# Six transformer layers on eight cores: both masks ahead of the scores, the end of the first stage in pieces, new lists of pieces

## The chip, the cores and the metric

The kernel runs on the 8 cores of one Trainium2 chip. Each core has TensorE (PE: matmuls and transposes; its weight loads are PEld), VectorE (DVE), ScalarE (ACT), GpSimd (POOL) and SyncE (SP), which here only issues DMAs. ScalarE issues a few DMAs too. The metric is the device time in microseconds of the slowest core; less is better. The cores don't talk to each other, and all run the same program.

## The reference

```python
x = layernorm(x + causal_attention(x))            # (4, 1024, 128), one head of 128
for i in range(6):
    x = attn_layer(shift_tokens(x), Wqkv[i], q_scale[i], k_scale[i], Wo[i]) + x
    x = ffn_layer(shift_tokens(x), g[i], b[i], W1[i], b1[i], W2[i], b2[i]) + x
return layernorm(x0 + x)                          # x0: the input of the six layers
```

`attn_layer` has 16 heads of 64. q and k are normalised per head (l2), scaled, and rotated; windows of 32 queries look at their own 32 keys and at the 32 before, under a mask; softmax, times v, times `Wo`. `ffn_layer` normalises over the features, multiplies by `W1`, gates with gelu, and multiplies by `W2`. `shift_tokens` takes the upper half of the features from the token before.

## The kernel before

Two cores share a sequence. Each computes 640 tokens: 5 tiles of 128 in each of 6 layers, so 30 tiles T = 0 to 29 (`ALL`), with T = 5l + i. The feed-forward part goes in 3 chunks of a layer (2, 2 and 1 tiles), 18 in all.

The first stage (the one-head attention) is written out engine by engine. Its end is one function on each engine, `rest_of_first`. Then each engine has one loop `for s in STEPS` with a list of pieces, `at_tile(s - offset, piece)`: a piece runs for tile T at step T + offset, in the order of the list. So offsets and places in the list together fix one order of instructions on each engine, and nothing else does: the engines wait for each other by semaphores. No engine reorders around a wait. Steps in which a piece has nothing to do emit nothing, so the absolute offsets are of no account, only the order that comes out.

The order for one tile on PE is: `project_k` and `project_q` (L625 to L627, three matmuls to a product), `turn_k`, `weigh` of the tile before (L686), `turn_q` (transposes, all at L604), `scores(T, 0)`, `turn_o(T-1)` twice, `scores(T, 1)`, `lower(T, 0)` (L676), `outputs(T-1)` (L695), `values` (the v product), `lower(T, 1)`. In 3 of 5 tiles the parts `up` (L729 to L731) of a chunk stand before `scores(T, 0)` (0 and 1) and after `scores(T, 1)` (2). `scores(T, j)` first writes the mask into bank 4 + j by a matmul with a bf16 identity (L661, 128 x 512), then adds 32 small matmuls (L665, 32 columns of weights each). Banks 4 and 5 are free once `share(T-1)` on DVE has read them (L1128).

On DVE a tile is: `scale_k` (L1101), `total`, `inverse`, `rotate_k` (L1051, L1055), `share` (L1128), `rotate_q`, `top(T, 0)` (L1106, needs `scores(T, 0)`), `sum_k` (L1083), `top(T, 1)`, `floor_k`, `sum_q`, `add_x` (L1133, needs `outputs`), the low part `xs_lo` of the next input (`fetch`, L1031, L1032), `centre` (L1146), and more. On POOL: `add_k`, `add_q`, `norm_k` (L472), `squares`, `deviation`, `norm_q` (L477), `scale_q` (L490), and splits of weights. ACT copies what PE turned (L846, L886), squares (L863, L868), rounds weights (L332), makes the high part of the input (`fetch`, L836, L837), and issues the loads of `wo` (L313, `next_wo`) and of the feed-forward weights (`next_ff`). There is one buffer `wo`: the load for layer l+1 waits until `outputs` of the last tile of layer l is done, and `outputs` of the next tile waits for it. SP moves v into `vbd` with 16 DMAs a tile (L407) and loads the weights and the table `rot`, which DVE scales at L345.

Of the kernel before, what the change touches and what calls it, by code (L numbers as in the profile page):

```python
# [56 lines left out]
def build(nc, t):  # L57
    ctx = ExitStack()
    with ctx:
# [135 lines left out]
        STEPS = range(-3, ALL + 123)  # L195
# [182 lines left out]
        with nc.Block() as block:  # L378
# [50 lines left out]
            def _(pool):  # L429
# [78 lines left out]

                for s in STEPS:
                    at_tile(s - 81, add_k)  # L510
                    at_weights(s - 82, split_weights, W1_PIECE)
                    if s == -3:
                        rest_of_first()
                    at_tile(s - 81, add_q)
                    at_tile(s - 81, norm_k)
                    at_chunk(s - 80, squares)
                    at_chunk(s - 80, deviation)
                    at_tile(s - 81, norm_q)
                    at_tile(s - 81, scale_q)
                    at_weights(s - 80, split_weights, V_PIECE)  # L520
                    at_chunk(s - 94, last_deviation)
                    at_weights(s - 81, split_weights, K_PIECE)
                    at_weights(s - 81, split_weights, Q_PIECE)

            @block.tensor
            def _(pe):
# [125 lines left out]

                def scores(T, j):

                    o = T % SLOTS * P
                    take(pe, 4 + j, (exp_done, 2 * T + j + 1))
# [3 lines left out]
                    mask = maskw[:, 0:512] if T % TILES == 0 else maskw[:, 512:1024]  # L660
                    nc.tensor.matmul(ps[:, 4 + j, :], identb[:, :], mask, start=True, stop=True)  # L661
# [93 lines left out]
                for s in STEPS:  # L755
                    at_tile(s - 18, scores, 0)
                    at_tile(s - 19, turn_o, 0)
                    at_tile(s - 19, turn_o, 1)
                    at_tile(s - 18, scores, 1)
                    at_chunk(s - 17, up, 2)  # L760
                    at_tile(s - 18, lower, 0)
                    at_tile(s - 19, outputs)
                    at_chunk(s - 17, down)
                    at_tile(s - 17, values, 0)
                    at_tile(s - 17, values, 1)
                    at_chunk(s - 16, mean)
                    at_tile(s - 18, lower, 1)
                    at_tile(s - 16, project_k)
                    at_chunk(s - 16, variance)
                    at_tile(s - 18, turn_p, 0)  # L770
                    at_tile(s - 18, turn_p, 1)
                    at_chunk(s - 19, last_turn)
                    at_tile(s - 16, project_q, 0)
                    at_tile(s - 17, turn_k, 0)
                    at_tile(s - 17, turn_k, 1)
                    at_chunk(s - 16, spread)
                    at_tile(s - 16, project_q, 1)
                    at_tile(s - 18, weigh)
                    at_tile(s - 17, turn_q, 0)
                    at_tile(s - 17, turn_q, 1)  # L780
                    if s == -3:
                        rest_of_first()
                    at_chunk(s - 16, up, 0)
# [557 lines left out]
```

## Time and profile before

| | |
|---|---|
| median of 3 runs | 628.17 us (628.15 to 628.49) |
| the profiled execution | 628.61 us |
| its span, slowest core (all: 623.7 to 626.8) | 626.8 us |
| PE busy | 567.3 us (91%) |
| DVE busy | 505.2 us (81%) |
| POOL busy | 467.0 us (75%) |
| ACT busy | 413.0 us (66%) |
| mean granted clock of TensorE | 0.971 |

The span runs from the first to the last instruction of a core. PE is busy in nearly every slice, but its matmuls are pipelined, and their modelled lengths overlap: how long a group holds PE is read from the start of one group to the start of the next. In timelines a row gives the start in us, the duration in us, the engine and the line, the operation, out<-in, the shape, the number of merged instructions, and in brackets the idle time before it with what ended it. An idle row tells what was late; a row without one on the engine that others wait for tells that the engine itself was the limit.

### The profile page before, as it was taken

How to read it: one execution, taken by the hardware profiler on the slowest of the kernel's cores; microseconds unless marked ns; L12 is line 12 of the kernel's file. 1: busy time of each engine (PE TensorE's matmuls, PEld its weight loads, DVE VectorE, ACT ScalarE, POOL GpSimd, SP SyncE). 2: the span in 40 equal slices, each digit the busy share in tenths (PEclk: the TensorE clock that was granted, in tenths of full speed). 3: DMA queues.
4: the chain of work that ended last, by engine and by line, in shares of the span. 5: the costliest groups of instructions: out<-in, count | busy, mean ns of one | idle time of the engine just before them, and what ended most of it. 6: DMA issues, size and time to landing. Idle time of an engine off the chain costs nothing.

```text
span 626.8 us, 17685 instructions; the slowest of 8 cores (623.7 to 626.8 us)
## 1 busy us (share of the span) xinstructions
PE 567.3 (91%) x6675; PEld 469.9 (75%) x6675; DVE 505.2 (81%) x872; ACT 413.0 (66%) x696; POOL 467.0 (75%) x234
## 2 busy tenths in 40 slices
PE   4955899999999999999999999999999999999774
PEld 2644688788788878888788888788787787887563
DVE  0758999899888798988898998897988898987334
ACT  3613676868778867778857688777778677776321
POOL 7447898877888877898877888877888876777001
PEclk9977999999999999999999999999999999999985
DMA  7320433254433344343363334243332223221200
GB/s 213 113 84 24 111 91 101 75 114 105 107 82 100 81 111 116 91 101 82 80 120 108 87 100 103 70 118 107 93 93 50 69 70 97 72 57 44 52 1 21
DMA packets 34590, 55.09 MB, mean 88 GB/s; under 512 B 9806, under 2 KB 14156, under 8 KB 34508
## 3 DMA queue, kind: packets, MB, share of 16 engines
q1 hardware_dynamic: 31258, 50.45, 31.8%
q10 hardware_dynamic: 3250, 3.52, 1.9%
q8 instruction: 55, 0.90, 0.6%
q14 instruction: 27, 0.22, 0.1%
HBM read 22.14 MB, written 0.33 MB: 36 GB/s over the span
## 4 chain that ended last, share of the span: by engine, by line
PE 44%; POOL 22%; DVE 16%; issue 13%; ACT 2%; DMA 1%; SPq 1%; DVEq 0%; POOLq 0%
PE ps L604 9%; POOL rn L477 7%; POOL rn L472 7%; PE ps L665 6%; POOL t L490 5%; PE ps L695 4%; DVE t L1055 3%; PE ps L686 3%; PE ps L625 3%; PE ps L740 3%; PE ps L627 2%; PE ps L626 2%; DVE t L1051 2%; PE ps L729 2%; DVE ss L1083 2%
## 5 line engine op out<-in xcount | busy, mean ns | idle before, releaser
L472 POOL TENSOR_TENSOR rn<-ss,half 128x16 f32<-128x16 f32 x30 | 87.3, 2910 | 19.4 <-DVE ss L1092 17.8
L477 POOL TENSOR_TENSOR rn<-ss,half 128x16 f32<-128x16 f32 x30 | 87.1, 2904 | 9.8 <-DVE ss L1096 9.8
L1051 DVE TENSOR_TENSOR t<-ps,rot 128x1024 f32<-128x1024 f32 x60 | 73.2, 1219 | 16.8 <-ACT sq L863 14.6
L485 POOL TENSOR_TENSOR t<-t 128x1024 f32<-128x1024 f32 x30 | 71.1, 2369 | 19.8 <-DVE t L1055 19.7
L481 POOL TENSOR_TENSOR t<-t 128x1024 f32<-128x1024 f32 x30 | 73.2, 2439 | 13.2 <-DVE t L1055 13.1
L1055 DVE TENSOR_TENSOR t<-ps,rot 128x512 f32<-128x512 f32 x120 | 76.6, 680 | 0.0
L604 PE MATMUL ps<-ident,t 128*128 128x128 f32 x480 | 64.2, 276 | 8.4 <-POOL t L490 7.9
L886 ACT COPY kpad<-ps 64x512 f32<-64x512 f32 x120 | 69.7, 581 | 3.0 <-PE ps L604 0.8
L604 PEld LDWEIGHTS ps<-ident,t 128*128 128x128 f32 x480 | 53.6, 141 | 20.3 <-POOL t L490 12.3
L665 PE MATMUL ps<-kpad,qT 128*32 128x128 f32 x1920 | 64.9, 276 | 0.0
L625 PE MATMUL ps<-wqk_lo,xs_hi 128*128 128x512 f32 x120 | 54.2, 451 | 11.2 <-DVE xs_lo L1032 11.2
L686 PEld LDWEIGHTS ps<-vbd,pT 128*32 128x32 f32 x1920 | 52.4, 112 | 13.6 <-issue 13.6
L686 PE MATMUL ps<-vbd,pT 128*32 128x128 f32 x1920 | 60.3, 279 | 2.5 <-DMA vbd<-vsb 1.4
L665 PEld LDWEIGHTS ps<-kpad,qT 128*32 128x32 f32 x1920 | 48.8, 109 | 16.3 <-issue 16.3
L490 POOL TENSOR_TENSOR t<-t,rn 128x1024 f32<-128x1024 f32 x30 | 57.1, 1904 | 4.6 <-POOL rn L477 0.4
L695 PEld LDWEIGHTS ps<-oT,wo 128*128 128x128 f32 x480 | 58.2, 192 | 1.6 <-issue 0.9
L695 PE MATMUL ps<-oT,wo 128*128 128x128 f32 x480 | 58.5, 275 | 0.7 <-ACT oT L846 0.7
L846 ACT COPY pT<-ps 128x512 f32<-128x512 f32 x60 | 32.3, 591 | 36.0 <-PE ps L604 35.8
L846 ACT COPY oT<-ps 128x512 f32<-128x512 f32 x60 | 32.2, 590 | 30.2 <-PE ps L604 30.2
L911 ACT ACTIVATE prob<-ps 128x512 f32<-128x512 f32 x60 | 35.9, 598 | 23.1 <-PE ps L676 22.8
L1106 DVE TENSOR_REDUCE nmax<-ps 128x8 fp32r<-128x512 f32 x60 | 41.2, 686 | 10.8 <-PE ps L665 9.8
L627 PE MATMUL ps<-wqk_hi,xs_hi 128*128 128x512 f32 x120 | 48.0, 400 | 0.0
(133 smaller groups left out, 1427.9 us busy)
## 6 DMA issues: line engine op xcount, KB each, us to landing
vbd<-vsb SPq DMA_DIRECT2D x480, 64.0 KB, 2.0
raw<-in_wqkv SPq DMA_DIRECT2D x18, 512.0 KB, 4.1
rot<-in_rot SPq DMA_DIRECT2D x6, 640.0 KB, 4.8
wo<-in_wo ACTq DMA_DIRECT2D x5, 512.0 KB, 4.1
raw<-in_w SPq DMA_DIRECT2D x6, 341.0 KB, 3.2
qk_sc<-in_qk_sc SPq DMA_DIRECT2D x6, 128.0 KB, 6.2
w<-in_w ACTq DMA_DIRECT2D x5, 128.0 KB
t<-in_xT SPq DMA_DIRECT2D x1, 512.0 KB, 4.2
```

The lines of the kernel that those rows point to most:

```text
L472: nc.gpsimd.tensor_tensor(rn[:, T % 2, 1, :], ss[:, T % 2, 1, :], half[:, :], ALU.pow).then_inc(k_norm, 1)
L477: nc.gpsimd.tensor_tensor(rn[:, T % 2, 0, :], ss[:, T % 2, 0, :], half[:, :], ALU.pow).then_inc(q_norm, 1)
L481: nc.gpsimd.tensor_tensor(t1[:, 1, :], t1[:, 1, :], t2[:, 1, :], ALU.add).then_inc(k_added, 1)
L485: nc.gpsimd.tensor_tensor(t1[:, 0, :], t1[:, 0, :], t2[:, 0, :], ALU.add).then_inc(q_added, 1)
L490: nc.gpsimd.tensor_tensor(by_head(t1[:, 0, :]), by_head(t1[:, 0, :]), per_head(rn[:, T % 2, 0, :]), ALU.mult).then_inc(q_ready, 1)
L604: mm = nc.tensor.transpose(ps[:, bank, m * P:(m + 1) * P], src[:, o:o + P], ident[:, :])
L625: nc.tensor.matmul(ps[:, bank, :], xs_hi[:, T % 2, :], lo, start=True, stop=False)
L665: mm = nc.tensor.matmul(ps[w * WIN:(w + 1) * WIN, 4 + j, (m % 4) * P:(m % 4 + 1) * P], qT[:, T % 2, m, w * WIN:(w + 1) * WIN], kpad[:, m, ...
L686: mm = nc.tensor.matmul(ps[w * WIN:(w + 1) * WIN, 4 + m // 4, (m % 4) * P:(m % 4 + 1) * P], pT[:, m, w * WIN:(w + 1) * WIN], vbd[:, T % 2, ...
L695: mm = nc.tensor.matmul(ps[:, 1, 0:P], wo[:, m, :], oT[:, m, :], start=(m == 0), stop=(m == PAIRS - 1))
L1051: nc.vector.tensor_tensor(by_head(t1[:, g, :]), src, cos, ALU.mult).then_inc(done, 1)
L1055: nc.vector.tensor_tensor(by_head(t2[:, g, :])[:, :, e:e + DH // 2], src[:, :, DH // 2 - e:DH - e], sin, ALU.mult).then_inc(done, 1)
```

## The change

PE: the mask matmuls leave `scores` and become a piece `masks(T)` for both banks. It stands where `scores(T, 0)` stood; then come `turn_o(T-1)` twice, `scores(T, 0)` and `scores(T, 1)` together. `up` 1 moves from before the scores to after them. `last_turn` of the first chunk of layer 5 moves behind `up` of the last chunk.

End of the first stage: `rest_of_first` is cut into pieces at steps of their own. The order that comes out is the same as before on ACT, DVE and POOL; on PE `turn_x(4)` now comes behind `project_k(0)`.

The lists are rotated and renumbered. What changes in the order besides: on ACT and DVE `fetch` of the second tile of every layer (T = 1, 6, 11, ...) comes earlier: in layer 0 before everything of tile 0, later right behind the fetch of the first tile (ACT) or behind `scale_k` (DVE). On ACT the rounding of the next layer's K piece moves a tile later (in layer 0 from before `square_k(0)` to after `copy_v(0, 0)`); the Q piece and `fetch` of tiles T = 3 (mod 5) move from after to before `copy_o`; `carry_k` moves from after `exps(T, 0)` to after `copy_q`; `next_wo` moves from before `fetch(5l + 7)` into the next tile, behind `copy_q(5l + 6)` and the rounding of the Q piece; `next_ff` moves from after `fetch` to after `exps(T, 1)`; the V piece is rounded after `exps(T, 1)`. On DVE `floor_q` goes behind `centre`, `floor_k` behind `hidden` 2. On POOL the split of W1 goes before `add_k`.

The diff, with the removed lines of the long lists left out:

```diff
@@ -192,7 +192,7 @@
-        STEPS = range(-3, ALL + 123)
+        STEPS = range(-3, ALL + 111)
@@ -449,12 +449,9 @@
         pool.wait_ge(s1_xn, qt + 1)
         nc.gpsimd.tensor_copy(xnat[:, qt * P:(qt + 1) * P], xn1[:, qt % 2, :]).then_inc(s1_keep, 1)
-                def rest_of_first():
-
-        keep(TILES - 3)
-        for qt in range(TILES - 2, TILES):
-            deviation_1(qt)
-            keep(qt)
+                def keep_next(qt):
+        deviation_1(qt)
+        keep(qt)
                 for qt in range(TILES - 3):
         deviation_1(qt)
@@ -507,20 +504,24 @@
             nc.gpsimd.tensor_tensor(rs1[:, tile:tile + n], ve1[:, tile:tile + n], half[:, 0:n], ALU.pow).then_inc(f_rs, 1)
                 for s in STEPS:
...
+        at_weights(s - 80, split_weights, W1_PIECE)
+        at_tile(s - 79, add_k)
+        if s == 1:
+            keep_next(TILES - 2)
+        at_tile(s - 79, add_q)
+        at_tile(s - 79, norm_k)
+        at_chunk(s - 87, last_deviation)
+        if s == 3:
+            keep_next(TILES - 1)
+        at_chunk(s - 78, squares)
+        at_chunk(s - 78, deviation)
+        at_tile(s - 79, norm_q)
+        at_tile(s - 79, scale_q)
+        at_weights(s - 78, split_weights, V_PIECE)
+        at_weights(s - 79, split_weights, K_PIECE)
+        at_weights(s - 79, split_weights, Q_PIECE)
         if s == -3:
...
+            keep(TILES - 3)
             @block.tensor
             def _(pe):
@@ -578,14 +579,13 @@
                 pe.wait_ge(loaded, LOADED)
                 first_scores(0)
                 first_scores(1)
-                def rest_of_first():
-
+                def last_probs():
         turn_probs(TILES - 1)
         first_values(TILES - 2)
+
+                def last_values():
         turn_x(1)
         first_values(TILES - 1)
-        for qt in range(2, TILES):
-            turn_x(qt)
                 for qt in range(TILES - 1):
         turn_probs(qt)
@@ -650,15 +650,19 @@
         bank = take_ring(pe, "v", T, h)
         product(bank, T, wv_hi[:, h * 512:(h + 1) * 512], wv_lo[:, h * 512:(h + 1) * 512]).then_inc(turned["v"], 1)
+                def masks(T):
+
+        mask = maskw[:, 0:512] if T % TILES == 0 else maskw[:, 512:1024]
+        for j in range(2):
+            take(pe, 4 + j, (exp_done, 2 * T + j + 1))
+            nc.tensor.matmul(ps[:, 4 + j, :], identb[:, :], mask, start=True, stop=True)
+
                 def scores(T, j):
         o = T % SLOTS * P
-        take(pe, 4 + j, (exp_done, 2 * T + j + 1))
         pe.wait_ge(copied["q"], 2 * T + j + 1)
         pe.wait_ge(copied["k"], (2 * T + j + 1) * COPIES["k"])
         pe.wait_ge(k_carried, T // SLOTS + 1)
-        mask = maskw[:, 0:512] if T % TILES == 0 else maskw[:, 512:1024]
-        nc.tensor.matmul(ps[:, 4 + j, :], identb[:, :], mask, start=True, stop=True)
         for m in range(4 * j, 4 * j + 4):
             for w in range(NW):
                 c = o + w * WIN
@@ -753,35 +757,44 @@
             mm.then_inc(f_turned, 1)
                 for s in STEPS:
...
+        at_tile(s - 34, project_k)
+        at_chunk(s - 34, variance)
+        if s == 34:
+            turn_x(4)
+        at_tile(s - 36, turn_p, 0)
+        at_tile(s - 36, turn_p, 1)
+        at_tile(s - 34, project_q, 0)
+        at_tile(s - 35, turn_k, 0)
+        if s == 22:
+            turn_x(2)
+        at_tile(s - 35, turn_k, 1)
+        at_chunk(s - 34, spread)
+        at_tile(s - 34, project_q, 1)
+        at_tile(s - 36, weigh)
+        at_tile(s - 35, turn_q, 0)
+        at_tile(s - 35, turn_q, 1)
+        at_chunk(s - 34, up, 0)
+        at_tile(s - 35, masks)
+        at_tile(s - 36, turn_o, 0)
         if s == -3:
...
+            last_probs()
+        at_tile(s - 36, turn_o, 1)
+        at_tile(s - 35, scores, 0)
+        at_tile(s - 35, scores, 1)
+        if s == 26:
+            turn_x(3)
+        at_chunk(s - 34, up, 1)
+        at_chunk(s - 34, up, 2)
+        at_chunk(s - 38, last_turn)
+        at_tile(s - 35, lower, 0)
+        at_tile(s - 36, outputs)
+        at_chunk(s - 34, down)
+        at_tile(s - 34, values, 0)
+        at_tile(s - 34, values, 1)
+        if s == 10:
+            last_values()
+        at_chunk(s - 33, mean)
+        at_tile(s - 35, lower, 1)
             @block.scalar
             def _(act):
@@ -930,37 +938,43 @@
                 fetch(0)
                 for s in STEPS:
...
+        at_tile(s - 33, copy_k, 0)
+        at_chunk(s - 32, gain)
+        at_tile(s - 33, copy_k, 1)
+        at_tile(s - 32, square_q)
+        at_tile(s - 33, copy_q, 0)
+        if s == 21:
+            x_out(4)
+        if s == 9:
+            x_out(2)
+        at_tile(s - 33, copy_q, 1)
+        at_tile(s - 32, carry_k)
+        at_chunk(s - 32, gates, 0)
+        at_weights(s - 32, round_weights, Q_PIECE)
+        at_tile(s - 35, next_wo)
+        at_tile(s - 31, fetch_one_of, 3)
+        at_tile(s - 34, copy_o, 0)
         if s == -3:
...
+            x_out(1)
+        at_tile(s - 34, copy_o, 1)
+        at_chunk(s - 32, gates, 1)
+        at_chunk(s - 32, gates, 2)
+        at_tile(s - 33, exps, 0)
+        at_tile(s - 31, fetch_one_of, 0)
+        at_tile(s - 31, fetch_one_of, 2)
+        at_tile(s - 31, fetch_one_of, 4)
+        at_tile(s - 30, fetch_one_of, 1)
+        at_tile(s - 32, copy_v, 0)
+        at_weights(s - 31, round_weights, K_PIECE)
+        at_weights(s - 32, round_weights, W1_PIECE)
+        at_tile(s - 33, exps, 1)
+        at_chunk(s - 32, next_ff)
+        at_weights(s - 31, round_weights, V_PIECE)
+        at_tile(s - 33, copy_p, 0)
+        at_tile(s - 33, copy_p, 1)
+        if s == 11:
+            x_out(3)
+        at_tile(s - 31, square_k)
             @block.vector
             def _(dve):
@@ -1005,13 +1019,13 @@
-                def rest_of_first():
-
+                def last_probs():
-        for qt in range(TILES - 2, TILES):
-            moments(qt)
-            norm(qt)
+
+                def moments_and_norm(qt):
+        moments(qt)
+        norm(qt)
@@ -1210,42 +1224,46 @@
                 nc.vector.tensor_scalar(x, x, ag1[:, i, 0:1], rs1[:, i:i + 1], ALU.subtract, ALU.mult).then_inc(f_out, 1)
                 for s in STEPS:
...
+        at_tile(s - 59, rotate_q1)
+        at_tile(s - 60, top, 0)
+        at_tile(s - 59, sum_k)
+        at_tile(s - 60, top, 1)
+        at_chunk(s - 59, hidden, 0)
+        at_chunk(s - 59, hidden, 1)
+        at_chunk(s - 59, hidden, 2)
+        at_tile(s - 59, floor_k)
+        at_tile(s - 59, sum_q)
+        at_tile(s - 61, add_x)
+        at_chunk(s - 59, add_y)
+        at_tile(s - 58, fetch_one_of, 2)
+        at_chunk(s - 58, shift)
+        at_tile(s - 58, fetch_one_of, 4)
+        at_tile(s - 58, fetch_one_of, 3)
+        at_chunk(s - 58, centre)
+        at_chunk(s - 107, last_normed)
+        at_tile(s - 59, floor_q)
+        at_tile(s - 58, fetch_one_of, 0)
+        at_tile(s - 59, copy_v, 1)
+        at_tile(s - 59, scale_k)
+        at_tile(s - 57, fetch_one_of, 1)
+        at_chunk(s - 58, add_eps)
+        at_tile(s - 60, total)
+        at_chunk(s - 58, diagonal)
+        if s == -3:
+            last_probs()
+        at_tile(s - 55, next_rot)
+        at_tile(s - 60, inverse)
+        at_chunk(s - 58, normed)
+        at_tile(s - 58, rotate_k0)
+        at_tile(s - 58, rotate_k1)
+        at_chunk(s - 58, low_part)
+        at_tile(s - 60, share)
         at_chunk(s - 97, last_sum)
...
+        if s == 2:
+            moments_and_norm(TILES - 1)
         if s == -3:
...
+            moments_and_norm(TILES - 2)
+        at_tile(s - 58, rotate_q0)
 def first_token(half):
```

## Rows read from the trace of the kernel before

**Rows 1.** The page: its first line, and its chain that ended last, by engine

```profile
span 626.8 us, 17685 instructions; the slowest of 8 cores (623.7 to 626.8 us)
...
PE 44%; POOL 22%; DVE 16%; issue 13%; ACT 2%; DMA 1%; SPq 1%; DVEq 0%; POOLq 0%
```

**Rows 2.** Timeline of PE, a tile without `up` (T = 11), masks, scores, `turn_o`

```profile
257.48 0.39 PE L661 MATMUL ps<-maskw,identb 128*128 128x512 bf16 x1 [0.39 <-DVE on L1128]
257.80 1.08 PE L665 MATMUL ps<-kpad,qT 128*32 128x128 f32 x32
258.81 1.09 PE L604 MATMUL ps<-ident,on 128*128 128x128 f32 x8
259.74 0.38 PE L661 MATMUL ps<-maskw,identb 128*128 128x512 bf16 x1
...
261.38 1.95 PE L695 MATMUL ps<-oT,wo 128*128 128x128 f32 x16
```

**Rows 3.** Timeline of PE, `project_q`, `weigh` and the next `turn_q`

```profile
269.47 0.39 PE L626 MATMUL ps<-wqk_hi,xs_lo 128*128 128x512 f32 x1
269.70 0.40 PE L627 MATMUL ps<-wqk_hi,xs_hi 128*128 128x512 f32 x1
270.02 1.96 PE L686 MATMUL ps<-vbd,pT 128*32 128x128 f32 x64
272.67 1.09 PE L604 MATMUL ps<-ident,t 128*128 128x128 f32 x8 [0.69 <-POOL t L490]
```

**Rows 4.** Timeline of DVE, the same tile: `rotate_q`, `top(T, 0)`, `centre`

```profile
257.34 1.21 DVE L1051 TENSOR_TENSOR t<-ps,rot 128x1024 f32<-128x1024 f32 x1
...
259.67 0.68 DVE L1106 TENSOR_REDUCE nmax<-ps 128x8 fp32r<-128x512 f32 x1
...
264.97 0.29 DVE L1146 TENSOR_TENSOR xc<-ysh,ps 128x128 f32<-128x128 f32 x1 [0.23 <-PE ps L703]
```

**Rows 5.** Waits of all engines: engine, line, releaser, total us, times, longest

```profile
DVE nmax L1106 <- PE ps L665: 9.8, 18, 1.6
```

**Rows 6.** Timeline of ACT: load of `wo`, then `copy_q` and `copy_o`, next tile

```profile
246.26 0.33 ACTq L313 DMA_DIRECT2D wo<-in_wo  x1
...
256.80 1.07 ACT L846 COPY qT<-ps 128x512 f32<-128x512 f32 x2
259.56 1.07 ACT L846 COPY oT<-ps 128x512 f32<-128x512 f32 x2 [1.68 <-PE ps L604]
```

**Rows 7.** Issues of line L313: time from issue to landing

```profile
DMA to landing us min/median/max: 3.8/4.2/11.9
```

**Rows 8.** Busy time by stretch: engines, clock, share of the DMA engines, GB/s

```profile
246.00:250.00 4.00, 3.74 (x18) 2.85 (x18) 2.37 (x7) 2.46 (x6) 2.33 (x2) 1.00 0.47 130
...
257.00:261.00 4.00, 3.62 (x75) 2.64 (x74) 4.00 (x6) 2.29 (x5) 3.43 (x2) 1.00 0.35 84
```

**Rows 9.** Timeline of PE at the end of the first stage and in tile 1

```profile
45.34 0.34 PE L568 MATMUL ps<-ident,xn 128*128 128x128 f32 x1 [1.59 <-DVE xn L1002]
...
57.37 0.79 PE L625 MATMUL ps<-wqk_lo,xs_hi 128*128 128x512 f32 x1 [7.38 <-DVE xs_lo L1032]
...
61.12 1.03 PE L604 MATMUL ps<-ident,t 128*128 128x128 f32 x8
```

**Rows 10.** Timeline of ACT there: rounding of the K piece, first half of `fetch(1)`

```profile
46.01 1.05 ACT L332 CAST wqk_hi<-raw 128x1024 fp32r<-128x1024 f32 x1
...
49.54 0.28 ACT L836 CAST xs_hi<-xT 64x128 fp32r<-64x128 f32 x1
```

**Rows 11.** Timeline of DVE there: `rotate_k(0)`, `scale_k(0)`, `rotate_k(1)`

```profile
48.28 1.23 DVE L1051 TENSOR_TENSOR t<-ps,rot 128x1024 f32<-128x1024 f32 x1 [2.99 <-ACT sq L863]
...
58.57 1.23 DVE L1101 TENSOR_TENSOR t<-t,rn 128x1024 f32<-128x1024 f32 x1 [0.54 <-POOL rn L472]
...
62.36 1.23 DVE L1051 TENSOR_TENSOR t<-ps,rot 128x1024 f32<-128x1024 f32 x1 [1.15 <-PE ps L604]
```

**Rows 12.** Timeline of DVE, scaling of `rot` behind a boundary of layers

```profile
324.05 1.49 DVE L345 TENSOR_TENSOR rot<-rot,qk_sc 128x1280 f32<-128x1280 f32 x1 [0.59 <-DMA qk_sc<-in_qk_sc]
```

More of the change, by code:

```diff
@@ L755, in _ @@
                 for s in STEPS:
[L756 to L780, printed above, removed]
-                    if s == -3:
-                        rest_of_first()
-                    at_chunk(s - 16, up, 0)
-                    at_chunk(s - 16, up, 1)
+                    at_tile(s - 34, project_k)
+                    at_chunk(s - 34, variance)
+                    if s == 34:
+                        turn_x(4)
@@ L814, in _ @@
                 first_exps(1)
-                def rest_of_first():
-                    for qt in range(1, TILES):
-                        x_out(qt)
                 for qt in range(TILES):
@@ L932, in _ @@
                 for s in STEPS:
-                    at_tile(s - 24, next_wo)
-                    at_tile(s - 21, fetch_one_of, 4)
-                    at_chunk(s - 22, next_ff)
-                    at_tile(s - 21, fetch_one_of, 3)
-                    at_tile(s - 21, fetch_one_of, 2)
-                    at_tile(s - 22, copy_v, 0)
-                    at_weights(s - 22, round_weights, W1_PIECE)
-                    at_weights(s - 21, round_weights, V_PIECE)
-                    at_tile(s - 23, exps, 1)
@@ L942, in _ @@
-                    at_weights(s - 20, round_weights, K_PIECE)
-                    if s == -3:
-                        rest_of_first()
-                    at_tile(s - 23, copy_p, 0)
-                    at_tile(s - 23, copy_p, 1)
-                    at_tile(s - 21, square_k)
-                    at_tile(s - 22, copy_k, 0)
-                    at_chunk(s - 21, gain)
-                    at_tile(s - 22, copy_k, 1)
-                    at_tile(s - 21, square_q)
-                    at_tile(s - 22, copy_q, 0)
@@ L953, in _ @@
-                    at_tile(s - 20, fetch_one_of, 1)
-                    at_tile(s - 22, copy_q, 1)
-                    at_chunk(s - 21, gates, 0)
-                    at_tile(s - 23, copy_o, 0)
-                    at_tile(s - 23, copy_o, 1)
-                    at_weights(s - 21, round_weights, Q_PIECE)
-                    at_chunk(s - 21, gates, 1)
-                    at_chunk(s - 21, gates, 2)
-                    at_tile(s - 22, exps, 0)
-                    at_tile(s - 21, carry_k)
-                    at_tile(s - 20, fetch_one_of, 0)
+                    at_tile(s - 33, copy_k, 0)
@@ L1212, in _ @@
                 for s in STEPS:
-                    at_chunk(s - 57, add_y)
-                    at_tile(s - 56, fetch_one_of, 2)
-                    at_tile(s - 57, floor_q)
-                    at_chunk(s - 56, shift)
-                    at_tile(s - 56, fetch_one_of, 3)
-                    at_tile(s - 56, fetch_one_of, 1)
-                    at_tile(s - 56, fetch_one_of, 4)
-                    at_tile(s - 56, fetch_one_of, 0)
-                    at_chunk(s - 56, centre)
-                    at_tile(s - 57, copy_v, 1)
@@ L1234, in _ @@
-                    at_tile(s - 58, share)
-                    at_tile(s - 56, rotate_q0)
-                    at_tile(s - 56, rotate_q1)
-                    at_tile(s - 57, top, 0)
-                    at_tile(s - 56, sum_k)
-                    at_tile(s - 57, top, 1)
-                    at_chunk(s - 56, hidden, 0)
-                    at_chunk(s - 56, hidden, 1)
-                    at_tile(s - 56, floor_k)
-                    at_chunk(s - 56, hidden, 2)
-                    at_chunk(s - 119, last_normed)
```

27 lines of the change are left out of this document (removed).

## The prediction

> **What bounds the kernel now.** I read the page first: the chain that ended last is 44% PE, 22% POOL, 16% DVE and 13% issue [rows 1]. So no engine is the bound alone; a loop through three of them is, and one has to go through a tile. Then the timelines of PE, DVE, ACT and POOL over the same 90 us (one layer), and last the waits and the loads.
>
> Tile T = 11 is the plain case. PE finishes `turn_q`, idles 0.39 us until `share` on DVE has freed the banks, and starts mask 0 at 257.48, the scores at 257.80, `turn_o` at 258.81, mask 1 at 259.74, `outputs` at 261.38 [rows 2]. Nothing on PE is idle in between: that stretch of 3.9 us is PE's own. DVE works beside it without a break, from `rotate_q` at 257.34 to `top(T, 0)` at 259.67 [rows 4]. The loop closes over `outputs`, `values` and `mean` on PE, `centre` on DVE at 264.97 (it waited 0.23 us for PE) [rows 4], then `squares`, `deviation`, `norm_q`, `scale_q` on POOL, and PE waits 0.69 us for that before the next `turn_q` at 272.67 [rows 3]. So an edit counts if it moves `outputs`, `mean`, `centre`, or the data that they need.
>
> **The change part by part.** Gains are negative.
>
> *Masks and scores.* The same matmuls are issued, 2 masks and 64 small ones a tile. What can be saved is the passage between kinds of weights. L626 to L627 start 0.23 us apart, but L627 to the first 32-column matmul of `weigh` (L686) 0.32 us [rows 3]; a mask to its scores also takes 0.32 us [rows 2]. So entering a group of 32-column weights costs about 0.09 us, and the new order enters it once a tile instead of twice; leaving it may cost some more. Per tile the bounds are 0 (the passages are hidden) and 0.22 us (both ends paid); I take 0.12, nearest to the one difference that rows show.
> This switching has a page. The Trainium skill, TensorEngine Tiling (Array Packing), says that changing the tiling mode drains TensorE. The row of 0.32 against 0.23 us agrees; if the drain were free, this term would be 0 and the sum 1.9 us higher.
>
> There is a price beside it. `scores(T, 0)` now starts after two masks and 0.93 us of `turn_o` (258.81 to 259.74), so it ends about 260.0 in tile 11, and `top(T, 0)`, which DVE was ready for at 259.67 [rows 4], comes 0.3 to 0.4 us late. In the tiles with `up`, moving `up` 1 behind the scores gives 0.7 us back to `scores`, and DVE already waits before `top` today, 18 times and 9.8 us in all, 0.5 us each [rows 5]: that wait lies before `top(T, 1)`, and moves before `top(T, 0)`. So nothing is lost there. The gates of `up` 1 and 2 lie behind `copy_o` on ACT and end when they did. In the tiles without `up` DVE's lateness reaches `centre`, whose own slack is 0.23 us, and eats PE's 0.12. Hence 16 tiles with `up` (18 chunks, of which the last two have no scores beside them) at 0.12: **-1.9 us** (0 to -3.5; if DVE's lateness isn't covered, the rival below). The ring banks that `turn_o` takes wait for `copy_q`; in tile 11 both copies are done at 256.80 + 1.07 = 257.9 [rows 6], before the masks end, so that wait costs nothing.
>
> *The start.* `fetch(1)` now comes before tile 0 on ACT and DVE. Today PE stands idle 7.38 us until `xs_lo(1)` is there, at 57.37, and only behind `project_k(1)` and half of `project_q(1)` comes `turn_k(0)`, at 61.12 [rows 9]. But `scale_k(0)` is done at 58.57 + 1.2 = 59.7 [rows 11]; `rotate_k(1)` on DVE waits for `turn_k(0)` and starts at 62.36, after 1.15 us of idle time [rows 11]. Afterwards `project_k(1)` runs inside the idle stretch. Besides, ACT does the K rounding (1.05 us) later, and two casts of 0.3 us instead [rows 10]: `square_k(0)` waits for the casts, from 46.0 to 46.6, not until 47.2. So `rotate_k(0)`, at 48.28 [rows 11], and all behind it gains 0.6 us. `project_k(0)` runs before `turn_x(4)`, in its 1.59 us of idle time [rows 9], so it is no longer late either. Then `scale_k(0)` ends at 59.1, `turn_k(0)` runs at 1.2 GHz in about 1.7 us (twice the 0.8 that it needs at full clock, as PE has been idle), and `rotate_k(1)` starts near 61.0, 1.4 us sooner. Bounds: 0.6 (only ACT's part arrives, POOL being next) and 1.8 us. I take **-1.4 us**. After it, PE, DVE and POOL each wait for this chain, so it moves the whole rest.
>
> *The load of `wo`.* It waits for `outputs` of the last tile of a layer, and is issued right then today, at 246.26; it lands 4.2 us later (3.8 at best) [rows 7] and is needed at 261.38 [rows 2, 6]. That is 11 us of cover. Now it is issued behind `copy_q` of the next tile and what is queued there. The second `copy_q` starts at 257.3; ACT's queue can be ahead of the engine by an instruction or more (the 246.26 lies inside the exp before it), so I take 257.1 to 257.4 for the issue. It lands at 261.3 to 261.6 if it meets no traffic. But it does: the DMA engines were 0.47 busy while `wo` came in mostly alone, and are 0.35 busy at 257 to 261 with SP's moves of v alone [rows 8]. Together they are not over 1, but `wo` has its bytes within half of its window. I add 0 to 1.2 us, take 0.5, and get 261.9, against `outputs` at 261.38 now. Cost 0.5 us a layer (0 to 1.3), in the 5 layers that load: **+2.6 us** (0 to +6.5). PE stands, and behind it are `values`, `mean`, `centre`: the path named above, so all of it counts.
> The Trainium skill, Trainium Kernel Development and Optimization, Key Constraints, says that DMAs issued from SP, ACT and POOL all run on the same 16 DMA engines and interleave. That bears on the addition; no row before the change has the two together. Without contention the sum would be 2.6 us lower.
>
> *The other moves.* `next_ff` three instructions later: its loads were issued before `copy_v` and held ACT some 0.8 us; now they are issued while ACT waits anyway (0 to -0.1 a layer). `fetch(5l+1)` before `copy_v(5l-1)`: it waits for `values` and takes 0.6 us, so SP's moves start 0.1 us later (0 to 0.6). There the scaling of `rot` waits for SP's last load already [rows 12], so this counts. These two cancel. The rounding of Q (1 us) and a fetch (0.6) now stand before `copy_o`: from 257.9 to 259.5, where ACT idled 1.68 us until 259.56 [rows 6]; `outputs` needs `copy_o` by 261.3, so they are covered; with `carry_k` (0.6) besides in two layers, barely. `floor_q`, `floor_k`, the W1 split move behind work on which POOL waits longer. `last_turn` leaves a place where PE idles. All 0, together within 0.6 us either way.
>
> Sum: -1.9 - 1.4 + 2.6 + 0 = -0.7 us. The profiled execution took 628.61 us (span 626.8, 1.8 around it), 0.44 above the median; I apply the difference to the median: **627.5 us**.
>
> **The rivals.**
> 1. *The load of `wo` lands in time.* For it: issue at 257.1 plus 3.8 to 4.2 is 261.3 at most, and `outputs` starts at 261.3. Against it: the traffic. Then the sum is -3.3 and the time **624.9 us**.
> 2. *The load of `wo` lands late and decides.* Place: `outputs` of the first tile of layers 1 to 5. Price: with landing at 262.6, 1.2 us each, 6 us in all, sum +2.7, **630.9 us**. It decides from 0.66 us per layer on: 5 x 0.66 is the 3.3 us that the rest gives. For it: engines at 0.35 before `wo` comes. Against it: half of that traffic are pauses.
> 3. *DVE becomes the limit.* `top(T, 0)` late by 0.4 us in every tile, uncovered also in the 16 tiles with `up`: these give +0.2 instead of -0.12, sum +4.4, **632.6 us**. Against it: DVE's wait there today.
> 4. *The change doesn't do what it says.* The passages are hidden, ACT and POOL take back the start, `wo` costs little: **628.2 us**.
>
> **How the numbers follow.** Chances: forecast 0.42, with its own range 626.2 to 628.8; rival 1 0.27; rival 2 0.18; rival 3 0.05; rival 4 0.08. A measurement of this kernel can tell 0.2%, that is 1.26 us: faster is below 626.9, slower above 629.4. Of the forecast's 0.42, 0.13 are faster, 0.28 the same, 0.01 slower. So faster 0.13 + 0.27 = 0.40; same 0.28 + 0.08 = 0.36; slower 0.01 + 0.18 + 0.05 = 0.24. The range takes in rivals 1, 2 and 4: 624.3 to 631.3.
>
> **What the profile would show.** Masks right: two L661 about 0.23 us apart, and from the first mask to `outputs` 3.8 us instead of 3.9 where nothing waits; wrong if it is 3.9. DVE: the idle time before L1106 stays near 10 us; wrong if it passes 15. Start: `project_k(1)` near 50 us, and `rotate_k(1)` near 61.0. `wo`: its issue about 4 us before `outputs`, and an idle time of PE before L695 in 5 places, by a DMA; none means rival 1, over 0.7 us each rival 2. The forecast is wrong above all if that load's cost is misjudged, as five times one unmeasured overlap is the largest term.

## The result and the profile after

The changed kernel takes **635.11 us** (median of four executions), against 628.16 before. In the slow state, which some executions of every kernel fall into (here one of the four, 663.43 us), the cores of one die run at a lower clock and take longer; ratios, intervals and every time from here on leave such executions out. The other three took 634.49 to 635.56 us, median 634.66: ratio 1.0106, interval 1.0086 to 1.0126, that is 6.7 us more. The forecast was 627.5, and its range ended at 631.3: it was wrong.

The page after, its first line, its busy times and its chain by engine; the chain answers to [rows 1]:

```profile
span 633.7 us, 17595 instructions; the slowest of 8 cores (626.1 to 633.7 us)
...
PE 561.3 (89%) x6645; PEld 474.6 (75%) x6675; DVE 511.9 (81%) x872; ACT 412.7 (65%) x696; POOL 467.0 (74%) x234
...
PE 37%; POOL 24%; DVE 18%; issue 16%; ACT 3%; DMA 1%; SPq 0%; DVEq 0%; POOLq 0%; ACTq 0%
```

Two things stand in it. The spread of the cores has grown from 3 us to 7.6, so something may now cost one core more than another. And the chain goes by DVE and POOL more, by PE less. The whole is spread thin, though, so I cut it into stretches. `add_y` on DVE runs once a chunk; from its start in the three chunks of a layer, core by core, against the same core before:

```
change of a stretch, us        each layer holds
                               boundary tile   tile of the     one tile
                               + a tile        late wo         with up
                               with up         + one with up
after                          +0.88           -0.2 to +1.3,   -0.22
                                               twice +3.2, +3.5
```

The boundary tile is the first of a layer's tiles that has no `up`. The first column holds on all cores (two single values are lower) and in four of the five layers (0.6 in the fifth). The sixth layer is left out: its first stretch differs by up to 3 us either way from the kernel before, in every run below too. On core 1 the three stretches read 36.85, 34.80 and 19.85 us in the timeline of DVE after:

```profile
209.48 0.48 DVE L1196 SCALAR_TENSOR_TENSOR xT<-ps,vec,yT 128x256 f32<-128x256 f32 x1 [0.78 <-PE ps L744]
...
246.33 0.48 DVE L1196 SCALAR_TENSOR_TENSOR xT<-ps,vec,yT 128x256 f32<-128x256 f32 x1 [0.78 <-PE ps L744]
...
281.13 0.35 DVE L1196 SCALAR_TENSOR_TENSOR xT<-ps,vec,yT 128x128 f32<-128x128 f32 x1 [0.25 <-PE ps L744]
...
300.98 0.48 DVE L1196 SCALAR_TENSOR_TENSOR xT<-ps,vec,yT 128x256 f32<-128x256 f32 x1 [0.77 <-PE ps L744]
```

and before, on the same core, 35.98, 34.37 and 20.05:

```profile
211.68 0.48 DVE L1182 SCALAR_TENSOR_TENSOR xT<-ps,vec,yT 128x256 f32<-128x256 f32 x1 [0.87 <-PE ps L740]
...
247.66 0.48 DVE L1182 SCALAR_TENSOR_TENSOR xT<-ps,vec,yT 128x256 f32<-128x256 f32 x1 [0.88 <-PE ps L740]
...
282.03 0.35 DVE L1182 SCALAR_TENSOR_TENSOR xT<-ps,vec,yT 128x128 f32<-128x128 f32 x1 [0.38 <-PE ps L740]
...
302.08 0.48 DVE L1182 SCALAR_TENSOR_TENSOR xT<-ps,vec,yT 128x256 f32<-128x256 f32 x1 [0.88 <-PE ps L740]
```

So a tile with `up` gained more than was forecast (0.2 us, not 0.12), and two places of a layer lost.

**Place one: the boundary tile.** DVE there, on the slowest core (4):

```profile
214.82 1.23 DVE L1115 TENSOR_TENSOR t<-t,rn 128x1024 f32<-128x1024 f32 x1
215.96 0.28 DVE L1045 TENSOR_TENSOR xs_lo<-xT,xs_hi 64x128 fp32r<-64x128 f32 x1
216.27 1.98 DVE L1046 TENSOR_TENSOR xs_lo<-xT,xs_hi 64x128 fp32r<-64x128 f32 x1
218.28 1.22 DVE L1131 TENSOR_REDUCE den<-prob 128x16 f32<-128x1024 f32 x1
```

The second half of `xs_lo` takes 1.98 us; the first, of the same shape, 0.28. GpSimd in the same stretch:

```profile
213.15 2.91 POOL L474 TENSOR_TENSOR rn<-ss,half 128x16 f32<-128x16 f32 x1
216.20 1.91 POOL L487 TENSOR_TENSOR t<-t,rn 128x1024 f32<-128x1024 f32 x1
```

`scale_q` starts on POOL 0.07 us ahead of that half and ends at 218.11; the half ends at 218.25. It happens once in each of layers 1 to 5, in the same place (124.98, 216.27, 310.81, 401.74 and 493.89 us, each 1.98 to 2.00 us); the other 25 rows of the line stay at 0.29, as the median shows:

```profile
L1046 DVE TENSOR_TENSOR xs_lo<-xT,xs_hi x30: 289/290/1997, 36.4 to 562.9; 64x128 fp32r<-64x128 f32 x30
```

Behind it on DVE stand `den` and the output's copy, and PE waits for that before the first mask, 1.63 us instead of 0.40. PE after (core 4), then before (core 3):

```profile
220.82 1.09 PE L604 MATMUL ps<-ident,t 128*128 128x128 f32 x8
223.55 0.38 PE L658 MATMUL ps<-maskw,identb 128*128 128x512 bf16 x1 [1.63 <-DVE on L1142]
```

```profile
220.12 1.09 PE L604 MATMUL ps<-ident,t 128*128 128x128 f32 x8
221.61 0.38 PE L661 MATMUL ps<-maskw,identb 128*128 128x512 bf16 x1 [0.40 <-DVE on L1128]
```

The Trainium skill, SBUF — State Buffer, Who interferes with whom, states that a VectorE instruction with two SBUF inputs and a GpSimd instruction that reads SBUF contend for one shared pair of ports, and that whichever comes second is blocked for the whole of the first. The two rows agree: second by 0.07 us, done 0.14 us after the other. But the same rows show that not every GpSimd instruction does this: `norm_q` (L474) ran from 213.15 to 216.06, reads SBUF too, and `scale_k` (L1115) and the first half of `xs_lo` (L1045), both with two SBUF inputs, started beside it and kept their 1.23 and 0.28 us. There the measurement decides.

The half and its neighbour cost DVE 2.3 us. Before, DVE stood idle 1.07 us a little later, which takes up a part of it, and 1.23 us more of waiting reach PE:

```profile
217.81 1.23 DVE L1051 TENSOR_TENSOR t<-ps,rot 128x1024 f32<-128x1024 f32 x1 [1.07 <-ACT sq L863]
```

**Place two: the load of `wo`.** PE on core 4, in the tile behind the load, with the timeline of ACT's issue ahead of it:

```profile
258.40 1.07 ACT L854 COPY qT<-ps 128x512 f32<-128x512 f32 x2
258.99 0.34 ACTq L313 DMA_DIRECT2D wo<-in_wo  x1
```

```profile
262.40 0.48 PE L680 MATMUL ps<-nmax,identr 128*128 128x512 f32 x1
264.96 3.13 PE L699 MATMUL ps<-oT,wo 128*128 128x128 f32 x16 [2.08 <-DMA wo<-in_wo]
```

The load took 5.7 us here. The stretches around it (columns: window; busy time of PE, PEld, DVE, ACT, POOL; granted clock; share of the DMA engines; GB/s):

```profile
262.00:265.00 3.00, 0.92 (x21) 0.44 (x10) 3.00 (x5) 1.28 (x3) 2.58 (x2) 1.00 0.86 266
265.00:268.00 3.00, 3.00 (x17) 3.00 (x18) 0.27 (x1) 0.00 (x0) 2.13 (x1) 0.61 0.03 11
268.00:271.00 3.00, 3.00 (x14) 2.45 (x14) 1.95 (x8) 0.97 (x2) 0.38 (x1) 0.82 0.00 0
```

PE stood 2.08 us; then the granted clock fell from 1.00 to 0.61 (part of the stretch at 1.2 instead of 2.4 GHz), and `outputs` took 3.13 us instead of 1.95 [rows 2]. A late load is paid twice there. On core 0 a wait of 1.88 us was followed by `outputs` of 2.52 us. On core 1, where the waits were 1.4 us or less, the clock stayed up. The length of the wait alone doesn't decide it: in run 5 below, a wait of 1.74 us was followed by a lower clock and one of 1.93 was not (`outputs` on core 0, then on core 2):

```profile
259.83 3.56 PE L699 MATMUL ps<-oT,wo 128*128 128x128 f32 x16 [1.74 <-DMA wo<-in_wo]
```

```profile
260.98 2.02 PE L699 MATMUL ps<-oT,wo 128*128 128x128 f32 x16 [1.93 <-DMA wo<-in_wo]
```

Of the 160 late loads in the traces of after and of runs 1, 5 and 7, seven made PE wait 1.7 us or more, and five of these were followed by a lower clock; none of the others was.

### The profile page after: what moved, and what is told of

Read it like the earlier page. It is cut to its first block, busy times and chain, and to the rows that moved or that the text cites. A ratio compares the mean times of both kernels' runs of the same rounds, so it can differ in the third digit from the quotient of the medians.

```text
span 633.7 us, 17595 instructions; the slowest of 8 cores (626.1 to 633.7 us)
## 1 busy us (share of the span) xinstructions
PE 561.3 (89%) x6645; PEld 474.6 (75%) x6675; DVE 511.9 (81%) x872; ACT 412.7 (65%) x696; POOL 467.0 (74%) x234
## 4 chain that ended last, share of the span: by engine, by line
PE 37%; POOL 24%; DVE 18%; issue 16%; ACT 3%; DMA 1%; SPq 0%; DVEq 0%; POOLq 0%; ACTq 0%
PE ps L604 9%; POOL rn L474 8%; POOL rn L469 7%; PE ps L669 6%; POOL t L487 5%; PE ps L699 3%; DVE ss L1097 3%; PE ps L744 2%; DVE on L1142 2%; DVE t L1069 2%; DVE xs_lo L1046 2%; PE ps L733 2%; PE ps L625 2%; POOL rstd L498 2%; PE ps L658 2%
## 5 line engine op out<-in xcount | busy, mean ns | idle before, releaser
L474 POOL TENSOR_TENSOR rn<-ss,half 128x16 f32<-128x16 f32 x30 | 87.1, 2904 | 5.8 <-DVE ss L1110 5.8
L699 PE MATMUL ps<-oT,wo 128*128 128x128 f32 x480 | 60.1, 279 | 4.6 <-DMA wo<-in_wo 4.2
L669 PE MATMUL ps<-kpad,qT 128*32 128x128 f32 x1920 | 58.6, 274 | 0.0
L669 PEld LDWEIGHTS ps<-kpad,qT 128*32 128x32 f32 x1920 | 50.6, 110 | 5.3 <-issue 4.8
L1120 DVE TENSOR_REDUCE nmax<-ps 128x8 fp32r<-128x512 f32 x60 | 41.2, 686 | 13.3 <-PE ps L669 13.2
L626 PE MATMUL ps<-wqk_hi,xs_lo 128*128 128x512 f32 x120 | 48.0, 400 | 0.0
```

The costliest lines, as they stand in the source:

```text
L474: nc.gpsimd.tensor_tensor(rn[:, T % 2, 0, :], ss[:, T % 2, 0, :], half[:, :], ALU.pow).then_inc(q_norm, 1)
L669: mm = nc.tensor.matmul(ps[w * WIN:(w + 1) * WIN, 4 + j, (m % 4) * P:(m % 4 + 1) * P], qT[:, T % 2, m, w * WIN:(w + 1) * WIN], kpad[:, m, ...
L699: mm = nc.tensor.matmul(ps[:, 1, 0:P], wo[:, m, :], oT[:, m, :], start=(m == 0), stop=(m == PAIRS - 1))
```

## The experiments

Ratios are against the kernel before, run on the same chip. The theory, once place one was seen: **F** (the fetch of the second tile behind `scale_k`) and **W** (the late `wo`) cost 4 to 6 us each, and masks and start gain. Its rivals: that the masks themselves make DVE late (rival 3 of the prediction), and that the late load explains all.

**1. The fetch put back** (in layers 1 to 5; in layer 0 it stays early)

```diff
+                    at_tile(s - 58, fetch_second, False)
...
-                    at_tile(s - 57, fetch_one_of, 1)
+                    at_tile(s - 57, fetch_second, True)
```

> The changed kernel, but on VectorE xs_lo of the second tile of layers 1 to 5 goes back behind shift; ScalarE's part stays early, and layer 0 stays as changed. Theory P (VectorE's xs_lo lands beside scale_q on GpSimd and is held 1.7 us): the 5 long rows of xs_lo (1.99 us) go back to 0.29, the stretch from the first to the second chunk of each layer loses its +0.88 us, and the time falls by 4 to 4.5 us, to about 631. Theory W (the late load of wo does it all): no change of more than 0.5 us. Theory M (the scores come too late for top on VectorE): no change.

Measured: 628.40 us, ratio 1.0011 [0.9997, 1.0025], by the ratios 6.0 us less than after. The boundary stretch went from +0.88 to -0.15 on every core, in the layer that had 0.6 to -0.40: the fetch's place cost 1.03 us a layer, about 5 us in all.

**2. The load of `wo` put back**

```diff
-                    at_tile(s - 35, next_wo)
...
+                    at_tile(s - 34, next_wo)
```

> The changed kernel, but the load of wo is issued right behind the last tile of the layer again. Theory W: TensorE's idle time before outputs on the load goes, with the clock drop behind it on the slowest cores, and the time falls by 3 us (5 stalls of 0.5) to 6 us (with one drop of the clock), to 629 to 632, with less spread between cores. Theory P alone: under 1 us. Theory M: no change.

Measured: 626.91 us, 0.9979 [0.9968, 0.9990]: by the ratios 8.0 us less than after, more than the 3 to 6 expected. The middle stretch is -0.29 in all layers and cores, the boundary stretch stays at +0.89. The load now lands in 3.6 us (the longest in such a view is the first layer's load, which SP issues at the start):

```profile
DMA to landing us min/median/max: 3.5/3.6/11.8
```

**3. Both put back**

> Both of these. P and W together: the sum of the two, about 8 to 10 us less than the changed kernel, 625 to 627, which would be under the kernel before. If P and W are the same 4 us counted twice: 630 or 631. Theory M: stays near 634.

Measured: **622.81 us**, 0.9922 [0.9902, 0.9941]: faster than both kernels, its interval lies clear of 1, and the time is below the 625 to 627 expected. Stretches: -0.15, -0.29, -0.22 (the boundary stretch now and then 0.3 off in one layer). With F and W gone, what is left of the change gains. Apart the two edits took off 6.0 and 8.0 us, together 11.6 and not 14.0: in a time that is that of the slowest core, they don't simply add. The first line of its page:

```profile
span 621.1 us, 17625 instructions; the slowest of 8 cores (616.3 to 621.1 us)
```

**4. Masks and scores alone, in the kernel before**

```diff
-                    at_tile(s - 18, scores, 0)
+                    at_tile(s - 18, masks)
...
+                    at_tile(s - 18, scores, 0)
...
+                    at_chunk(s - 17, up, 1)
...
-                    at_chunk(s - 16, up, 1)
```

> The kernel before, with the masks as a piece of their own ahead of turn_o and both scores, and up 1 behind them; nothing else. By the trace of the changed kernel a tile with up gains 0.22 us: 16 of them 3.5 us, less what the tiles without up lose on VectorE: 624.5 to 626.5. Theory M (VectorE waits for the later scores of half 0): 630 or more.

Measured: 626.36 us, 0.9973 [0.9962, 0.9984]. Stretches +0.16, -0.29, -0.25. So rival 3 falls: the masks gain as a whole, but not in every tile. A tile with `up` gains 0.25; then the boundary tile loses 0.16 + 0.25 = 0.41, and the other tile without `up` gains 0.29 - 0.25 = 0.04. The order on PE in a tile with `up`, after, core 1:

```profile
329.52 0.60 PE L658 MATMUL ps<-maskw,identb 128*128 128x512 bf16 x2
329.96 1.04 PE L604 MATMUL ps<-ident,on 128*128 128x128 f32 x8
330.93 1.96 PE L669 MATMUL ps<-kpad,qT 128*32 128x128 f32 x64
332.82 0.38 PE L733 MATMUL ps<-xn_hi,w_lo 128*128 128x256 f32 x1
```

From the first mask to the work behind the scores: 3.30 us. By [rows 2] it was 0.32 + 1.01 for a mask and its scores, twice, and 0.93 for `turn_o`: 3.59.

Most of the boundary tile's loss has a place in the trace. In run 4 ACT makes the high half of `fetch(5l+1)` between the two `copy_q`, the second copy comes 0.6 us later, and `turn_o`, whose bank waits for it, takes 1.34 us (core 0, ACT and then PE):

```profile
220.50 0.30 ACT L842 CAST xs_hi<-xT 64x128 fp32r<-64x128 f32 x1
220.82 0.59 ACT L851 COPY qT<-ps 128x512 f32<-128x512 f32 x1
```

```profile
220.83 1.34 PE L604 MATMUL ps<-ident,on 128*128 128x128 f32 x8
222.11 1.95 PE L669 MATMUL ps<-kpad,qT 128*32 128x128 f32 x64
```

In run 3, where ACT's half of that fetch is early, the same `turn_o` takes 1.04 us, the scores start 0.97 us behind it instead of 1.28, and the boundary stretch is 0.31 lower. No run moves that half alone.

**5. The fetch kept early, but ahead of `scale_k` instead of behind it.** If the price is the collision with `scale_q` and not the time that DVE spends, one place further up must free it.

```diff
-                    at_tile(s - 59, scale_k)
                     at_tile(s - 57, fetch_one_of, 1)
+                    at_tile(s - 59, scale_k)
```

> The changed kernel with one step on VectorE: xs_lo of the second tile of a layer goes right before scale_k, no longer right behind it. GpSimd is then in norm_q (2.9 us on 128x16) and no longer in scale_q (1.9 us on 128x1024). Theory P1 (it is scale_q that holds the second half of xs_lo): the 1.99 us rows go back to 0.29 although the fetch is as early as before, and the time falls by 4 us or more, as in e1 (to about 630). Theory P2 (an early fetch costs by itself, whatever GpSimd does): the time stays within 1 us of the changed kernel, and long rows may remain.

Measured: 628.68 us, 1.0009 [0.9995, 1.0023]. The long rows are gone, and the boundary stretch is -0.15, as with the fetch put back. DVE and then GpSimd in the boundary tile (core 1):

```profile
212.68 0.28 DVE L1045 TENSOR_TENSOR xs_lo<-xT,xs_hi 64x128 fp32r<-64x128 f32 x1
212.99 0.29 DVE L1046 TENSOR_TENSOR xs_lo<-xT,xs_hi 64x128 fp32r<-64x128 f32 x1
213.31 1.23 DVE L1115 TENSOR_TENSOR t<-t,rn 128x1024 f32<-128x1024 f32 x1
```

```profile
214.05 2.25 POOL L487 TENSOR_TENSOR t<-t,rn 128x1024 f32<-128x1024 f32 x1
```

Here `scale_k` came first, and `scale_q` on GpSimd is the one that is longer, 2.25 instead of 1.91: the 0.34 us lie within the 0.49 for which `scale_k` still ran beside it. The same instruction, the same work and one place earlier: so the collision is the cause, and not the 0.6 us of the fetch, which DVE's idle time behind it takes up.

**6. Both put back, and `turn_x(4)` ahead of `project_k(0)`.** On core 4 of after, where PE is at 1.2 GHz at the end of the first stage, `project_k(0)` ahead of it delays `turn_x(4)` by 1.0 us; on the seven others it starts within 0.1 us of its data. One could let it pass.

```diff
-                    at_tile(s - 34, project_k)
-                    at_chunk(s - 34, variance)
...
+                    at_tile(s - 34, project_k)
+                    at_chunk(s - 34, variance)
```

> e3, and turn_x(4) ahead of project_k(0) on TensorE again. In the changed kernel project_k(0) runs at 1.2 GHz on half of the cores and holds turn_x(4) back 0.9 us. Theory S (that wait costs the slow cores their gain at the start): up to 1 us less than e3 on the slowest core, 621.8 to 622.8. Rival: the start of the other cores loses the hidden project_k(0), and the time rises by up to 0.6 us, to 623.4.

Measured: 623.57 us, 0.9932 [0.9916, 0.9949]. The interval overlaps that of run 3, and the median is 0.8 us above it: no gain. The rival of the expectation fits the traces: from the end of the first stage's last `xn` on DVE to `rotate_k(1)` it takes 16.8 to 18.3 us by core here, and 16.2 on every core in run 3.

**7. The late load alone, in the kernel before**

```diff
-                    at_tile(s - 24, next_wo)
...
+                    at_tile(s - 24, next_wo)
```

> The kernel before, with nothing changed but the issue of the load of wo, one tile later, behind copy_q, as in the change. Theory W: TensorE idles before outputs in layers 1 to 5, 0.3 to 2 us each, and the time rises by 3 to 8 us (631 to 636), with spread from core to core. If W needs the rest of the change (the round of the Q piece and the fetch ahead of copy_o): under 1 us.

Measured: 633.50 us, 1.0087 [1.0072, 1.0102], so +5.4 us. The middle stretch is +0.1 to +1.7, once +4.12 (a wait of 2.25 us and `outputs` of 3.65), and over the five layers 4.3 us a core on average; the other two are 0. On the slowest core (0), waits, then landing:

```profile
PE ps L695 <- DMA wo<-in_wo: 3.9, 5, 1.1
```

```profile
DMA to landing us min/median/max: 4.4/5.0/10.0
```

**8. The start alone, in the kernel before** (`fetch(1)` ahead of tile 0 on ACT and DVE, the rounding of K's first piece behind `copy_v(0, 0)`; `project_k(0)` stays behind `turn_x(4)`)

```diff
+                    if s == -3:
+                        fetch(1)
...
-                    at_tile(s - 20, fetch_one_of, 1)
+                    at_tile(s - 20, fetch_second, False)
```

> The kernel before, with fetch(1) on ScalarE and VectorE ahead of tile 0 and the rounding of layer 1's K piece behind copy_v(0, 0); project_k(0) stays behind turn_x(4). Theory: project_k(1) runs near 50 us instead of 57, rotate_k(1) starts 1.4 us sooner, and every core is 1.4 us sooner at its first add_y: 626.7 (626 to 627.3). Rival (GpSimd takes it back): within 0.5 us of the kernel before.

Measured: 627.67 us, 0.9991 [0.9981, 1.0001]: not told apart from no change. Up to the first `add_y` the eight cores gained 0.74 us on average, from -1.73 to +0.76; the later stretches are 0 but for the last layer's. But the mean of run 4, where nothing but the masks differs up to there, is -0.7 too. So the start's own scatter between executions (up to 3 us on one core) hides the term in the time. It lies ahead of the end of the last `xn`, which comes at 42.6 to 45.4 us by core and execution, whatever the edit. From there to `rotate_k(1)` the traces tell it: 17.0 to 19.7 us before, 16.8 to 18.2 in this run.

**9. The fetch put back, and `wo` issued behind `copy_p` of its tile,** that is 9.1 to 9.2 us ahead of `outputs` (249.6 to 258.8 on its core 0), against 15.1 before and some 4 after. It asks how late the load may be.

```diff
-                    at_tile(s - 35, next_wo)
...
+                    at_tile(s - 34, next_wo)
```

(here the added line stands behind `copy_p`, not behind `exps(T, 0)`)

> As e1 (xs_lo back), and the load of wo is issued behind copy_p of the same tile: some 6 us earlier than in the changed kernel, but still beside SP's moves of v. Theory W1 (it is the missing cover that costs, not the traffic as such): landing stays at 4 us or more, yet TensorE doesn't idle on it, f1 to f2 is -0.3 us per layer, and the time is that of e3, 622.5 to 623.5. Theory W2 (the load beside the moves of v slows those, and that costs): above 625.

Measured: 622.98 us, 0.9918 [0.9899, 0.9938], the same as run 3. On its slowest core:

```profile
249.72 0.34 ACTq L313 DMA_DIRECT2D wo<-in_wo  x1
```

```profile
DMA to landing us min/median/max: 4.5/5.0/12.3
```

Over the five loads of all eight cores it lands in 4.4 us in the median (3.9 to 5.2), nearly as late as in run 7 (4.7; 3.9 to 6.3) and later than in run 3 (3.6), and the middle stretch is -0.29 in all layers and cores, as in run 3: the slower transfer itself costs nothing here; only the lost cover does.

**10. As 4, but `up` 1 stays ahead of the masks**

> e4 without the move of up 1: it stays before the masks. If the move of up 1 pays for the later scores in the tiles with up, VectorE's wait before top gets longer there, and the stretches between chunks with one such tile (-0.25 us in e4) go to 0 or above: 627 to 629. If the gain is TensorE's alone: unchanged against e4, 626.4.

Measured in a single execution, whose time says little: 629.22 us; stretches +0.45, +0.04, -0.07 on all cores (0 or above was expected for the last). DVE's wait before `top`, here and then in run 4:

```profile
DVE nmax L1111 <- PE ps L669: 26.0, 30, 2.6
```

```profile
DVE nmax L1111 <- PE ps L669: 14.8, 29, 2.6
```

Without the move of `up` 1 the order of the masks gains next to nothing: 0.07 us where it was 0.25. That move pays what the later `scores(T, 0)` costs.

## Why the prediction was wrong

**The other moves: the step that failed outright.** The prediction put `fetch(5l+1)` at 0.1 us and cancelled it against `next_ff`. It costed the two instructions by their duration in the place where they were (0.6 us), and only by what they delay ahead of `copy_v`; the new place on DVE, behind `scale_k`, and what GpSimd runs beside it there stand in no term. The second half takes 1.98 us there. By run 1 the step costs 1.03 us a layer; runs 5 and 1 together show that it is the collision. This is 5 us of the 7.6 between forecast and result. The rest of these moves wasn't 0 within 0.6 us either: they gained 0.31 us a layer in the boundary stretch, 1.5 us in all. By the rows under run 4 that is ACT's half of the same fetch, which no longer stands between the two `copy_q`; no run moves it alone.

**The load of `wo`: mechanism right, size wrong.** Predicted was a wait before `outputs` in 5 places, issue some 4 us ahead. It was there. The landing, taken as 4.2 us plus 0.5, wasn't too short: over the 40 loads of after it is 4.4 us in the median, from 3.8 to 5.7. But the wait was 0.78 us a load on average and up to 2.08, not 0.5. Instead of 2.6 us in all, the middle stretches lost 4.3 us a core on average alone (run 7), and after, counted from the -0.29 that they have without the load, 4.5 on average, 6.1 on core 4 and 7.0 on core 0. Four things were missing. `outputs` starts 0.24 us after the landing, which the sum left out. The cover was 3.95 us from the issue to where `outputs` could have started, not 4.1. The clock: a wait of 2.08 us was followed by a fall to 1.2 GHz, and `outputs` took 1.18 us longer. And the metric: the time is that of the slowest of eight cores, and how late the load lands differs by core and layer, so a rare long wait can count almost in full. That is how the time moved by 5.4 us in run 7 and by 8.0 between after and run 2. Rival 2 (1.2 us each, 6 us in all) came nearest to the size; it had 0.18. With the fetch's 5 us beside it, no single rival could give 635.

**Masks: the sum right by luck, its parts not.** -1.9 us was forecast from 16 tiles at 0.12. Run 4 gives 5 x (0.16 - 0.29 - 0.25) = -1.9 in the stretches and -1.7 in the time. But a tile with `up` gains 0.25 (both ends of the passage, just over the upper bound of 0.22), and the boundary tile loses 0.41, where "DVE's lateness eats PE's 0.12" meant nothing lost. The prediction read in tile 11 that `turn_o`'s wait for `copy_q` costs nothing; in the boundary tile, where the fetch stood between the copies, it cost 0.31. The idle time before `top` was to stay near 10 us, wrong above 15: it is 13.2 after, and 14.8 in run 4.

```profile
DVE nmax L1120 <- PE ps L669: 13.2, 29, 2.6
```

That `up` 1 makes up for it was right; run 10 shows it. Entering the 32-column weights once instead of twice saves time: 3.30 us for what took 3.59. That agrees with the page that the prediction cites, the Trainium skill, TensorEngine Tiling (Array Packing), Key Properties, by which changing the tiling mode drains TensorE; the rows don't separate such a drain from what else a passage costs.

**The start: mechanism right, size right only on average.** `project_k(1)` came at 48.38 on core 1, in the old idle time, and `rotate_k(1)` at 59.40 instead of 62.36 [rows 11]. But core 1 ended its first stage 2.1 us sooner than the core that was read, so both are to be counted from the end of the last `xn`. Core 3 before, then core 1 after:

```profile
44.94 0.35 DVE L1002 TENSOR_SCALAR xn<-on,ag,rs 128x128 f32<-128x128 f32 x1 [0.66 <-POOL rs L445]
```

```profile
42.84 0.35 DVE L1016 TENSOR_SCALAR xn<-on,ag,rs 128x128 f32<-128x128 f32 x1 [0.66 <-POOL rs L445]
...
48.38 0.47 PE L625 MATMUL ps<-wqk_lo,xs_hi 128*128 128x512 f32 x1 [2.03 <-DVE t L1069]
...
57.22 1.97 PE L604 MATMUL ps<-ident,t 128*128 128x128 f32 x8 [5.79 <-DVE t L1115]
...
59.40 1.23 DVE L1065 TENSOR_TENSOR t<-ps,rot 128x1024 f32<-128x1024 f32 x1 [0.83 <-PE ps L604]
```

From that end to `rotate_k(1)` it was 17.1 us on core 3 before and is 16.2 on core 1 after: 0.9 us gained, where 1.4 was forecast. The trace read was that of one of the two cores with the shortest chain: the others took 18.6 to 19.7 us before, and after all take 16.2 but core 4 (17.3). So the gain is 2.3 us on average up to `rotate_k(1)` and 2.1 up to the first `add_y`, some 0.4 of which run 4 has by the masks alone. Both parts of the mechanism are real: run 8, with the early fetch alone, takes 16.8 to 18.2, and only with `project_k(0)` ahead of `turn_x(4)` does it come to 16.2. `turn_k(0)` ran at half clock, as taken (1.97 us for 1.7).

**The sum.** Core 4, the slowest, is 8.7 us over its own time before (625.0): 0.8 up to the first `add_y` (its first stage ended 2.0 us later, the rest gained 1.2), 7.6 in the stretches, 0.3 behind. The stretches hold the fetch (5 x 1.03 = 5.2), the load (6.1), the masks (-1.9) and 5 x -0.31 = -1.5 of the other moves, by which the boundary stretch of run 3 (-0.15) is below that of run 4 (+0.16): 7.9 together. Core 1 ended where it did before: it had 5.6 in the stretches, but -3.5 in the start and -2.1 at the end. Why start and end differ by up to 3 us between executions of one core stays open; at the end the granted clock falls at different moments (in 600 to 610 us of after it is 0.73 on core 0 and 1.00 on core 1).

## What to carry to other kernels

Before moving a small VectorE instruction, look at what GpSimd runs in the place where it goes: beside `scale_q` (a tensor_tensor of 128x1024) an instruction of 0.3 us with two SBUF inputs took 2, and beside `norm_q` (128x16, though 2.9 us long) it did not. One place up or down decides. A load that is moved later loses nothing until its cover is gone, and then it loses with interest, by PE's wait, by PE's clock, and by the unluckiest of the cores; 9 us of cover were as good as 15 here, and 4 us were not enough for a landing of 3.8 to 5.7. Before a term is read from one core, it is worth reading it on the others: the start was 0.9 us on one and over 3 on another. And a change of several edits wants its edits one by one: this one held a gain of 0.8% under two small moves that cost 1.8%.

## What the runs showed of the hardware

- A VectorE instruction of 0.29 us took 1.98 us beside a GpSimd instruction that had started 0.07 us earlier; the other way round (run 5), GpSimd's took 2.25 instead of 1.91. Beside `norm_q`, a GpSimd instruction on 128x16 that ran 2.9 us, VectorE's kept their 0.28, 0.29 and 1.23 us.
- The same load of 512 KB landed 3.5 us after its issue in the quiet place (run 2, median of 40), 4.7 and 4.4 us in busier ones (runs 7 and 9), and 5.7 once, with the DMA engines 0.86 busy.
- A wait of PE of 2.08 us was followed by a granted clock of 0.61 and 0.82. In the same place, 5 of 7 waits of 1.74 to 2.25 us were followed by a longer `outputs` (2.52 to 3.65 us), and none of the 153 others, up to 1.62 us, was.
- Two scores groups in one run of 64 small matmuls, behind both masks and `turn_o`: 3.30 us for what took 3.59 in pieces.
